# A recommendation tower on one core: look-ups by one-hot products placed in the first two blocks, and another way into the program

## The chip, the cores and the metric

One NeuronCore of a Trainium2 chip runs the whole program. The metric is the device time of one execution in microseconds, the median of the runs. Engines are named as in the profile: PE (TensorE, matmuls), PEld (its weight loads), DVE (VectorE), ACT (ScalarE), POOL (GpSimd) and SP (SyncE, which only issues transfers).

## What is computed

For each of 2048 rows, 40 embedding vectors of 32 numbers are looked up, all 780 pairs of them go through a 32x32 matrix of their own, and the 780 results with 16 dense inputs go through three layers.

```python
e = jnp.stack([tbl_f[ids[:, f]] for f in range(40)], axis=1)      # (2048, 40, 32)
iidx, jidx = jnp.triu_indices(40, k=1)                            # 780 pairs
z = jnp.einsum('bpd,pde,bpe->bp', e[:, iidx, :], bilinear_matrices, e[:, jidx, :])
h = jnp.concatenate([z, dense_ctx], axis=1)                       # 796 columns
h = jnp.maximum(h @ W_top1 + b_top1, 0.0)                         # 512
h = jnp.maximum(h @ W_top2 + b_top2, 0.0)                         # 256
y = h @ W_top3                                                    # (2048, 1)
```

The tables have 1000 to 125000 rows. Everything is float32.

## The kernel before

**Blocks, chunks, units, cycles.** The 2048 rows are cut into five blocks of 256, 512, 512, 512 and 256 (`ROWS`). Four fields make a chunk of 128 partitions, so there are ten chunks; they are taken from chunk 9 down to chunk 0. A unit (a, J) is the product of chunk a with the 16 matrices that join it to chunk J; there are 55, and the units of one a follow one another. A cycle is one unit of a 512-row block, or up to two units of a 256-row block: 32 cycles in blocks 0 and 4, 55 in the others, 229 in all. Blocks begin at cycles 0, 32, 87, 142 and 197.

**One cycle.** `project` multiplies the four fields of chunk a by their matrices into PSUM (U), in two halves. `multiply` on VectorE multiplies each half by chunk J's vectors into `prod`. `sum_up` adds over the 32 numbers by a product with a 0/1 matrix into `bank_z`. U has three places (`U_SLOTS`), for halves and turns alike, so the product of cycle g+1 waits until the first multiply of cycle g is done.

**Where the vectors come from.** 33 fields are gathered by GpSimd from DRAM, 128 rows per indirect transfer, 528 of them, in the order of `TURNS`; TensorE turns a chunk's rows (`turn`) and ScalarE copies them into `x_T`. The seven fields with small tables that make up chunk 9 and three quarters of chunk 0 are looked up by products instead (`look`): a table is held as three bf16 parts, VectorE compares the indices (spread to 125 partitions, `idx_wide`) with row numbers, which gives ones and zeros (`one_hot`), and TensorE multiplies the parts with them into the bank `misc`. A look of one block and group has ten parts (`KC`); group 0 has four fields, group 1 three. The one-hots have four buffers (`ONES`): a one-hot waits until TensorE has used the one four before it.

**The order.** TensorE's loop is written out as passes g = -1 to 228: the product of cycle g+1, the sum of cycle g-1, the parts placed at g (`MISC_AT[g]`, parts of looks and of the previous block's MLP), the turns placed at g (`TURN_AT[g]`). VectorE does the two multiplies of g and then the one-hots of pass g+1. Before the change `shares` spreads these jobs over the block in fixed shares; each of them needs `misc`, so a job begins after ScalarE has copied the one before it. The placed looks (block, group) are in passes:

| look | passes before | passes after |
|---|---|---|
| (0,1) | 16 to 19 | 0 to 3 |
| (1,0) | 25 to 28 | 4 to 7 |
| (1,1) | 60 to 67 | 8 to 11 |
| (2,0) | 77 to 84 | 12 to 15 |
| (2,1) | 115 to 122 | 16 to 19 |
| (3,0) | 132 to 139 | 20 to 23 |
| (3,1) | 170 to 177 | 39 to 43 |
| (4,0) | 187 to 194 | 46 to 49 |
| (4,1) | 213 to 216 | 50 to 53 |

**The opening.** The indices of all rows are turned by TensorE (L619), copied by ScalarE (L410), stored to DRAM and read back 125 times (L280) before the first one-hot; the tables of group 0 are split into three parts by ScalarE and VectorE in turn (L359, L456, L361, L459), then the ten parts of look (0,0) run (L519), then group 1 is split.

Lines of the profile: product L564, multiply L485, sum L581, look matmuls L519, one-hots L469, turns L542, MLP L611, gathers L348, loads of `idx_wide` L280.

Of the kernel before, what the change touches and what calls it, by code (L numbers as in the profile page):

```python
# [125 lines left out]
def shares(o):  # L126

    found = [(("mlp", o - 1, j), ZT, 7) for j in range(H1 // P)] if o else [(None, 0, 28)]
    found.append((("look", o, 1), KC, 8))
    found += [(("mlp", o - 1, j), MLP_DEPTH[j], w) for j, w in ((4, 4), (5, 4), (6, 1))] if o else [(None, 0, 9)]  # L130
    return found + ([(("look", o + 1, 0), KC, 8)] if o + 1 < BLOCKS else [])


for _o in range(BLOCKS):
    _at, _n = 0, FIRST_CYCLE[_o + 1] - FIRST_CYCLE[_o] - 1
    for _job, _parts, _share in shares(_o):
        _cycles = max(1, _share * _n // (NU - 2)) if _job else _share * _n // (NU - 2)
        if _job:
            place(_job, _parts, FIRST_CYCLE[_o] + _at, _cycles)
        _at += _cycles  # L140
    assert _at <= _n
# [3 lines left out]
JOB_PARTS = {job: KC if job[0] == "look" else MLP_DEPTH[job[2]] for job in JOBS}  # L145
LOOK_ORDER = [job[1:] for job in JOBS if job[0] == "look"]
LOOK_PART = {(o, q, k): n * KC + k for n, (o, q) in enumerate(LOOK_ORDER) for k in range(KC)}

# [18 lines left out]
X_SLOTS, R_SLOTS, P_SLOTS, Z_SLOTS, ONES = 13, 12, 6, 10, 4  # L167


def x_slot(o, J):  # L170
    return (o * CHUNKS + CHUNK_OF_STEP.index(J)) % X_SLOTS
# [7 lines left out]
def dlrm_tower(nc, dense_ctx, ids, tables, W_top1, b_top1, W_top2, b_top2, W_top3, bil, out):  # L179
    with ExitStack() as ctx:  # L180
# [11 lines left out]
        idx_f = sb("idx_f", [P, BATCH // P, NL])  # L192
        idx_T = sb("idx_T", [NL, BATCH], F16)
# [6 lines left out]
        x_T = sb("x_T", [P, X_SLOTS, NB])  # L200
        W = sb("W", [P, W_COLS])
# [13 lines left out]
        y = sb("y", [1, NB])  # L215
        dense = sb("dense", [P, SUBS, CF, DIM])
# [16 lines left out]
        idx_f_made, idx_T_full, idx_T_made = sem("idx_f_made"), sem("idx_T_full"), sem("idx_T_made")  # L233
# [9 lines left out]
        z_kept = sem("z_kept")  # L243
# [9 lines left out]

        def last_use(n):

            o, c = divmod(n, CHUNKS)
            return 2 * (CYCLE_OF[(o, UNITS.index((0, CHUNK_OF_STEP[c])))] + 1)

        @block.sync
        def _(sp):  # L260
# [11 lines left out]
            def load_tabs(q):  # L272
                for f in GROUPS[q][1]:
                    sp.dma_start(stage[0:VOCAB[f] // KC, LOOKED.index(f), :],
                                 tables[f].rearrange("(p k) d -> p (k d)", k=KC)).then_inc(tabs_landed[q], 16)
# [20 lines left out]

            sp.wait_ge(stage_zeroed, 1)
            load_tabs(0)
# [56 lines left out]
        def _(act):  # L355
            def split_tabs(q):
                cols = group_cols(q)
                act.wait_ge(tabs_landed[q], 16 * len(GROUPS[q][1]))
                nc.scalar.activation(tabs[:, cols, 0, :], stage[:, cols, :], ACT.Copy).then_inc(hi_split, 1)  # L359
                act.wait_ge(rest_made, q + 1)  # L360
                nc.scalar.activation(tabs[:, cols, 1, :], rest[:, cols, :], ACT.Copy).then_inc(mid_split, 1)  # L361

            def keep_z(o, t):
                act.wait_ge(summed, CYCLE_OF[(o, min(NU, t * UPT + UPT) - 1)] + 1)
                at = o * ZT + t
                if at >= Z_SLOTS:
                    before = (at - Z_SLOTS) // ZT
                    act.wait_ge(mlp_full, before * RESULTS + H1 // P)
# [3 lines left out]
            def keep_turn(o, c):  # L372
                n, N = TURN[(o, c)], ROWS[o]
                at = 2 * (U_USE[("turn", o, c)] % U_SLOTS)
                if o * CHUNKS + c >= X_SLOTS:
                    act.wait_ge(multiplied, last_use(o * CHUNKS + c - X_SLOTS))
                act.wait_ge(turned, n + 1)
                lo, hi = DIM * GATHERED[c][0], DIM * GATHERED[c][-1] + DIM
                nc.scalar.activation(x_T[lo:hi, x_slot(o, CHUNK_OF_STEP[c]), 0:N], U[lo:hi, at, 0:N], ACT.Copy  # L379
                                     ).then_inc(turn_kept, 1)  # L380

            def keep_look(o, q):
                N, (J, fs) = ROWS[o], GROUPS[q]
# [50 lines left out]
        def _(dve):  # L434
            nc.vector.memset(stage[:], 0.0).then_inc(stage_zeroed, 1)
# [10 lines left out]
            nc.vector.memset(select[:], 0.0).then_inc(select_zeroed, 1)
            dve.wait_ge(select_zeroed, 1)
            for s in range(CF):
                at = CF * (UPT - 1) + s
                last = nc.vector.memset(select[s * DIM:(s + 1) * DIM, at:at + 1], 1.0)  # L450
            last.then_inc(constants, 1)

            def split_tabs(q):
                cols = group_cols(q)
                dve.wait_ge(hi_split, q + 1)
# [214 lines left out]
```

## Time and profile before

| | |
|---|---|
| median of 3 runs | 786.74 us (786.16 to 787.06) |
| profiled execution | 788.78 us, span 787.0 us |
| PE busy | 707.5 us, 90% |
| DVE busy | 564.0 us, 72% |
| POOL busy | 512.7 us, 65% |
| ACT busy | 76.2 us, 10% |
| mean granted clock of PE | 0.965 |

The span runs from the first to the last instruction; the profiled execution's own time lies 1.78 us above it. Busy PE time is modelled, so a pass is better judged by the distance between the starts of two products than by busy shares.

### The profile page before, as it was taken

What the parts mean: (1) busy time and instruction counts of PE and PEld (TensorE: products, weight loads), DVE (VectorE), ACT (ScalarE), POOL (GpSimd) and SP (SyncE); (2) the same over time, 40 slices, a digit from 0 to 9 for tenths busy, and PEclk for the clock granted to TensorE, in tenths of its full rate; (3) what the DMA queues carried; (4) which work ended last, traced back from release to release, by engine and by line L of the source; (5) the groups of instructions that cost most, each with busy time, mean ns of one, the idle gap of its engine ahead of it and who ended that gap; (6) DMA issues with size and microseconds to landing.
All of it is one profiled execution on the core that took longest, in us unless ns stands there. A gap on an engine that the chain in (4) does not pass through costs nothing.

```text
span 787.0 us, 18185 instructions
## 1 busy us (share of the span) xinstructions
PE 707.5 (90%) x7942; PEld 275.7 (35%) x7942; DVE 564.0 (72%) x584; ACT 76.2 (10%) x136; POOL 512.7 (65%) x535
## 2 busy tenths in 40 slices
PE   3577678958899999999999999999999999998988
PEld 1344444422232332332233233322233234445445
DVE  3657777636589889667788888677788796557660
ACT  2100010100000010110000100000001101010111
POOL 6777777777777777777777777777777777300000
PEclk8679999979899999999999999999999999999999
DMA  4974212100001101210001001100001001000000
GB/s 79 133 102 106 46 26 40 17 14 13 15 15 15 34 15 25 31 15 14 14 15 30 18 14 26 17 15 15 13 14 24 14 14 15 8 2 2 2 2 2
DMA packets 61369, 20.30 MB, mean 26 GB/s; under 512 B 46348, under 2 KB 60485, under 8 KB 61291
## 3 DMA queue, kind: packets, MB, share of 16 engines
q0 software_dynamic: 16896, 8.68, 8.4%
q1 hardware_dynamic: 44395, 10.46, 7.4%
q8 instruction: 63, 1.03, 0.6%
q14 instruction: 15, 0.12, 0.1%
HBM read 19.07 MB, written 0.04 MB: 24 GB/s over the span
## 4 chain that ended last, share of the span: by engine, by line
PE 62%; POOL 20%; issue 10%; DVE 8%; DMA 1%; ACT 0%; DVEq 0%
PE U L564 22%; POOL rows L348 20%; PE bank_z L581 17%; PE misc L611 14%; DVE prod L485 7%; PE misc L519 4%; PE U L542 3%; PE U L611 2%; DVE ones L469 1%; DMA idx<-in_ids 0%; PE bank_z L589 0%; DMA rows<-in_tbl,idx 0%; ACT h L402 0%; DVEq L478 0%; ACT y L406 0%
## 5 line engine op out<-in xcount | busy, mean ns | idle before, releaser
L485 DVE TENSOR_TENSOR prod<-U,x_T 128x1024 f32<-128x1024 f32 (+1 forms) x458 | 500.1, 1135 | 172.9 <-PE U L564 172.6
L348 POOL DMA_INDIRECT rows<-in_tbl,idx x528 | 511.9, 970 | 163.8 <-issue 160.3
L564 PE MATMUL U<-x_T,W 32*128 32x512 f32 (+1 forms) x2116 | 260.1, 554 | 46.4 <-DVE prod L485 40.8
L581 PE MATMUL bank_z<-prod,select 128*32 128x512 f32 (+1 forms) x2100 | 240.7, 527 | 0.0
L564 PEld LDWEIGHTS U<-x_T,W 32*128 32x128 f32 x2116 | 97.0, 188 | 167.5 <-DVE prod L485 105.6
L611 PE MATMUL misc<-z,W 128*32 128x512 f32 (+1 forms) x952 | 125.5, 533 | 0.0
L581 PEld LDWEIGHTS bank_z<-prod,select 128*32 128x32 f32 x2100 | 48.6, 110 | 157.7 <-DVE prod L485 85.3
L519 PE MATMUL misc<-ones,tabs 125*32 125x512 bf16 (+1 forms) x1050 | 72.7, 354 | 10.9 <-DVE ones L469 10.9
L469 DVE TENSOR_SCALAR ones<-idx_wide,row_of 125x2048 bf16<-125x2048 f16 (+3 forms) x100 | 59.4, 616 | 16.3 <-PE misc L519 13.4
L542 PE MATMUL U<-ident,rows 128*32 128x128 f32 x1056 | 47.5, 287 | 15.1 <-DMA rows<-in_tbl,idx 13.4
L611 PEld LDWEIGHTS misc<-z,W 128*32 128x32 f32 x952 | 35.8, 111 | 59.6 <-issue 56.0
L519 PEld LDWEIGHTS misc<-ones,tabs 125*32 125x32 bf16 x1050 | 37.5, 103 | 53.8 <-issue 36.7
L542 PEld LDWEIGHTS U<-ident,rows 128*32 128x32 f32 x1056 | 36.4, 115 | 34.8 <-issue 28.2
L379 ACT ACTIVATE x_T<-U 128x512 f32<-128x512 f32 (+3 forms) x45 | 22.9, 510 | 237.1 <-PE U L542 230.4
L369 ACT ACTIVATE z<-bank_z 128x512 f32<-128x512 f32 (+1 forms) x35 | 17.9, 512 | 251.2 <-PE bank_z L581 227.7
L611 PE MATMUL misc<-h,W 128*32 128x512 f32 (+3 forms) x272 | 37.8, 539 | 0.0
L399 ACT ACTIVATE h<-misc,b 128x512 f32<-128x512 f32 (+1 forms) x17 | 10.6, 624 | 82.7 <-PE misc L611 82.7
L611 PEld LDWEIGHTS misc<-h,W 128*32 128x32 f32 (+1 forms) x272 | 10.1, 109 | 21.6 <-issue 20.4
L611 PE MATMUL U<-z,W 128*32 128x256 f32 x168 | 11.5, 379 | 0.0
L619 PE MATMUL U<-ident,idx_f 128*7 128x128 f32 x32 | 6.2, 385 | 5.0 <-DVE idx_f L442 5.0
L402 ACT ACTIVATE h<-misc,b 128x512 f32<-128x512 f32 (+1 forms) x8 | 5.1, 634 | 45.2 <-PE misc L611 45.2
L456 DVE TENSOR_TENSOR prod<-prod,tabs 128x1280 f32<-128x1280 f32 (+1 forms) x2 | 2.7, 1326 | 9.0 <-ACT tabs L359 9.0
(35 smaller groups left out, 60.7 us busy)
## 6 DMA issues: line engine op xcount, KB each, us to landing
rows<-in_tbl,idx POOLq DMA_INDIRECT x528, 2.4
idx_wide<-idx_rows SPq DMA_DIRECT2D x3, 500.0 KB
idx_wide<-idx_rows SPq DMA_DIRECT2D x3, 375.0 KB
prod<-in_tbl SPq DMA_DIRECT2D x4, 156.2 KB
W<-in_W_top SPq DMA_DIRECT2D x1, 512.0 KB
idx_wide<-idx_rows SPq DMA_DIRECT2D x2, 250.0 KB
prod<-in_tbl SPq DMA_DIRECT2D x3, 125.0 KB
idx_wide<-idx_rows SPq DMA_DIRECT2D x2, 187.5 KB
```

Source lines behind the costliest of these rows:

```text
L348: nc.gpsimd.indirect_dma_start(out=rows[:, n % R_SLOTS, t, f, :], out_offset=None, in_=tables[field][:, :], in_offset=bass.IndirectOffsetO ...
L369: nc.scalar.activation(z[:, at % Z_SLOTS, 0:ROWS[o]], bank_z[:, 0:ROWS[o]], ACT.Copy).then_inc(z_kept, 1)
L379: nc.scalar.activation(x_T[lo:hi, x_slot(o, CHUNK_OF_STEP[c]), 0:N], U[lo:hi, at, 0:N], ACT.Copy).then_inc(turn_kept, 1)
L399: done = nc.scalar.activation(h1[:, j, 0:N], bank[:, 0:N], ACT.Relu, bias=b1[:, j:j + 1])
L469: nc.vector.tensor_scalar(ones[:, n % ONES, 0:len(fs), 0:N], idx_wide[q][:, :, 0:N], row_of[0:KP, k:k + 1], None, ALU.is_equal).then_inc(o ...
L485: last = nc.vector.tensor_tensor(prod[:, (2 * g + h) % P_SLOTS, 0:R, m * N:(m + n) * N].rearrange("p r (m n) -> p r m n", m=n), U[:, at:at ...
L519: last = nc.tensor.matmul(misc[f * DIM:(f + 1) * DIM, 0:N], tabs[0:KP, LOOKED.index(field), part, k * DIM:(k + 1) * DIM], ones[:, n % ONES ...
L542: last = nc.tensor.matmul(U[f * DIM:(f + 1) * DIM, at, t * P:(t + 1) * P], rows[:, n % R_SLOTS, t, f, :], ident[:], start=True, stop=True, ...
L564: last = nc.tensor.matmul(U[:, at + r % 2, m * N:(m + 1) * N], W[r * DIM:(r + 1) * DIM, at_W:at_W + P], x_T[r * DIM:(r + 1) * DIM, x_slot( ...
L581: last = nc.tensor.matmul(bank_z[r * DIM:(r + 1) * DIM, 0:N], sel, prod[:, (2 * g + r // 2) % P_SLOTS, r % 2, m * N:(m + 1) * N], start=(k ...
L611: last = nc.tensor.matmul(res, lhs, rhs, start=(t == 0), stop=(t == depth - 1), skip_group_check=True)
L619: last = nc.tensor.matmul(U[0:NL, t // SUBS, t % SUBS * P:(t % SUBS + 1) * P], idx_f[:, t, :], ident[:], start=True, stop=True, skip_group ...
```

## The change

Five things change.

- **Placing.** `place` now takes a list of jobs and spreads their parts over a stretch by weight. All looks stand in passes 0 to 23 and 39 to 53; block 0's MLP stands in passes 32 to 45, that of blocks 1 to 3 over the whole next block.
- **Opening.** The first block's indices of group 0 are spread to 125 partitions by eight products with a half-precision identity, without DRAM, and copied by ScalarE; four one-hots come before the table split; tables are split in two halves each; the store of the turned indices moves to ScalarE's queue; the `dense` and W1 memsets come after the second split.
- **Storage.** The results of the looks get a place of their own for every block (`x_look`), and `x_T` is a ring of 10 slots for the other eight chunks (13 for all ten before). A multiply over two units is one instruction only where both chunks are in the ring.
- **z.** A slot of `z` is free again after the last layer-1 product that reads it (`z_read`), not after all of layer 1.
- **SP's queue.** The loads of `idx_wide` stand between the loads of W and behind those of W1, and all of them before the later loads of `dense`.

```diff
+RINGED = [J for J in CHUNK_OF_STEP if J not in [a for a, _ in GROUPS]]
...
-def place(job, parts, first, cycles):
-    JOBS.append(job)
-    for i in range(parts):
-        MISC_AT[first + i * cycles // parts].append(job + (i,))
...
+def place(jobs, first, last):
+
+    weight = {job: 3 * NB if job[0] == "look" else 4 * ROWS[job[1]] for job in jobs}
+    total = sum(weight[job] * depth(job) for job in jobs)
+    done = 0
+    for job in jobs:
+        JOBS.append(job)
+        for i in range(depth(job)):
+            MISC_AT[first + done * (last - first) // total].append(job + (i,))
+            done += weight[job]
...
+place([("look", 0, 1), ("look", 1, 0), ("look", 1, 1), ("look", 2, 0), ("look", 2, 1), ("look", 3, 0)],
+      0, FIRST_CYCLE[1] * 3 // 4)
+place(mlp_jobs(0, range(4)) + [("look", 3, 1)] + mlp_jobs(0, range(4, RESULTS)) + [("look", 4, 0), ("look", 4, 1)],
+      FIRST_CYCLE[1], FIRST_CYCLE[1] + 22)
+for _o in range(2, BLOCKS):
+    place(mlp_jobs(_o - 1), FIRST_CYCLE[_o], FIRST_CYCLE[_o + 1] - 1)
...
-X_SLOTS, R_SLOTS, P_SLOTS, Z_SLOTS, ONES = 13, 12, 6, 10, 4
+X_SLOTS, R_SLOTS, P_SLOTS, Z_SLOTS, ONES = 10, 12, 6, 10, 4
...
+            load_wide(2, 0)
+            for c in range(8, CHUNKS):
                 load_W(c)
             sp.wait_ge(W1_zeroed, 1)
             for t, row, at, n in W1_LOADS:
                 sp.dma_start(W1[row:row + n, t, :], W_top1[at:at + n, :]).then_inc(mlp_loaded, 16)
+            load_wide(2, 1)
...
+                for h in range(2):
+                    nc.scalar.activation(tabs[0:KP, fs, 0, tab_cols(h)], stage[0:KP, fs, tab_cols(h)], ACT.Copy
+                                         ).then_inc(hi_split, 1)
...
+            act.wait_ge(wide_full, 1)
+            nc.scalar.activation(idx_wide[0][:, :, 0:ROWS[0]].rearrange("p (b s) n -> p b s n", s=2),
+                                 U[0:KP, 4:6, :].rearrange("p b (s n) -> p b s n", s=2), ACT.Copy
+                                 ).then_inc(wide_made, 1)
+            split_tabs(0)
...
+            dve.wait_ge(row_of_f_made, 1)
+            for k in range(ONES):
+                one_hot(0, 0, k)
             split_tabs(0)
-            dve.wait_ge(row_of_f_made, 1)
-            for k in range(KC):
+            for k in range(ONES, KC):
                 one_hot(0, 0, k)
...
+            split_tabs(1)
+            nc.vector.memset(dense[:], 0.0).then_inc(dense_zeroed, 1)
             nc.vector.memset(W1[:], 0.0).then_inc(W1_zeroed, 1)
-            split_tabs(1)
...
+                elif j == H1 // P - 1:
+                    last.then_inc(z_read, 1)
...
+            for s in range(CF):
+                for t in range(ROWS[0] // P):
+                    last = nc.tensor.matmul(U[0:KP, 4 + s // 2, (s % 2 * (ROWS[0] // P) + t) * P:][:, 0:P],
+                                            idx_h[:, t, s:s + 1].to_broadcast([P, KP]), ident_h[:],
+                                            start=True, stop=True, skip_group_check=True)
+            last.then_inc(wide_full, 1)
```

VectorE at the end of the opening, before the change (`ones` are the one-hots, `prod<-prod,tabs` the table split, `prod<-U,x_T` the multiplies):

```order
L469 TENSOR_SCALAR ones<-idx_wide,row_of 125x4x256 x10
L496 MEMSET W 128x3584
L456 TENSOR_TENSOR prod<-prod,tabs 128x960
L459 TENSOR_TENSOR tabs<-prod,tabs 128x3x320
L485 TENSOR_TENSOR prod<-U,x_T 128x2x256
L485 TENSOR_TENSOR prod<-U,x_T 128x256
L485 TENSOR_TENSOR prod<-U,x_T 128x1024 x4
```

The same place after the change:

```order
L496 TENSOR_TENSOR tabs<-prod,tabs 125x3x160 x2
L550 MEMSET dense 128x512
L551 MEMSET W 128x3584
L509 TENSOR_SCALAR ones<-idx_wide,row_of 125x3x256 x3
L530 TENSOR_TENSOR prod<-U,x_look 128x2x256
L530 TENSOR_TENSOR prod<-U,x_look 128x256
L509 TENSOR_SCALAR ones<-idx_wide,row_of 125x3x256 x2
L530 TENSOR_TENSOR prod<-U,x_look 128x2x256
L530 TENSOR_TENSOR prod<-U,x_T 128x2x256
```

One-hots of look (0,1) now stand in front of the first multiply and between the cycles from there on, three and two in turn, and the multiplies of a pair with chunk 9 are cut in two.

TensorE in block 2 at passes 114 to 116, before the change (L564 product, L581 sum, L519 look matmuls, L611 MLP):

```order
L564 MATMUL U<-x_T,W 128x512 x4
L581 MATMUL bank_z<-prod,select 32x512 x4
L611 MATMUL misc<-z,W 32x512 x4
L564 MATMUL U<-x_T,W 128x512 x4
L581 MATMUL bank_z<-prod,select 32x512 x3
L519 MATMUL misc<-ones,tabs 32x512 x18
L564 MATMUL U<-x_T,W 128x512 x4
L581 MATMUL bank_z<-prod,select 32x512 x4
L519 MATMUL misc<-ones,tabs 32x512 x9
```

And passes 114 to 117 after it (L619 product, L636 sum, L666 MLP):

```order
L619 MATMUL U<-x_T,W 128x512 x4
L636 MATMUL bank_z<-prod,select 32x512 x4
L666 MATMUL misc<-z,W 32x512 x4
L619 MATMUL U<-x_T,W 128x512 x4
L636 MATMUL bank_z<-prod,select 32x512 x3
L666 MATMUL misc<-z,W 32x512 x4
L619 MATMUL U<-x_T,W 128x512 x4
L636 MATMUL bank_z<-prod,select 32x512 x4
L666 MATMUL misc<-z,W 32x512 x4
L619 MATMUL U<-x_T,W 128x512 x4
L636 MATMUL bank_z<-prod,select 32x512 x4
L619 MATMUL U<-x_T,W 128x512 x4
```

Look (2,1) is gone from here; a pass carries one part of block 1's MLP or none.

## Rows read from the trace of the kernel before

**Rows 1.** The page's chain that ended last, shares by engine.

```profile
PE 62%; POOL 20%; issue 10%; DVE 8%; DMA 1%; ACT 0%; DVEq 0%
```

**Rows 2.** The chain in order of time, 195 to 225: start, duration, what.

```profile
210.12 2.26 DMA rows<-in_tbl,idx
```

**Rows 3.** Stretches: length, busy PE, PEld, DVE, ACT, POOL, clock, DMA share, GB/s.

```profile
115.63:221.44 105.81, 87.36 (x989) 34.44 (x989) 63.89 (x63) 7.09 (x13) 80.16 (x85) 0.89 0.13 20
221.44:320.76 99.32, 95.59 (x964) 31.53 (x965) 89.27 (x89) 8.81 (x16) 75.90 (x77) 1.00 0.14 23
```

**Rows 4.** Timeline of PE, passes 16 and 19: start, duration, engine, line, operation.

```profile
84.05 1.16 PE L564 MATMUL U<-x_T,W 32*128 32x256 f32 x16 [0.60 <-DVE prod L485]
...
96.92 1.17 PE L564 MATMUL U<-x_T,W 32*128 32x256 f32 x16 [1.14 <-DVE prod L485]
```

**Rows 5.** Timeline of PE, products of passes 60, 68 and 69.

```profile
240.99 1.14 PE L564 MATMUL U<-x_T,W 32*128 32x512 f32 x8 [0.22 <-DVE prod L485]
...
265.64 1.14 PE L564 MATMUL U<-x_T,W 32*128 32x512 f32 x8
...
268.25 1.14 PE L564 MATMUL U<-x_T,W 32*128 32x512 f32 x8
```

**Rows 6.** Timeline of DVE in pass 16; in brackets idle time and its releaser.

```profile
86.58 0.48 DVE L469 TENSOR_SCALAR ones<-idx_wide,row_of 125x768 bf16<-125x768 f16 x1 [2.29 <-PE misc L519]
```

**Rows 7.** Timeline of all engines, opening: first one-hots, first multiply, pass 0.

```profile
21.43 2.64 DVE L469 TENSOR_SCALAR ones<-idx_wide,row_of 125x1024 bf16<-125x1024 f16 x6 [2.81 <-DMA idx_wide<-idx_rows]
...
34.40 1.02 DVE L485 TENSOR_TENSOR prod<-U,x_T 128x512 f32<-128x512 f32 x2
...
35.57 2.11 PE L564 MATMUL U<-x_T,W 32*128 32x256 f32 x16 [5.69 <-DVE prod L485]
```

**Rows 8.** Timeline of PE, products of passes 26, 27 and 28.

```profile
122.16 0.71 PE L564 MATMUL U<-x_T,W 32*128 32x256 f32 x8 [0.79 <-DVE prod L485]
...
126.08 1.16 PE L564 MATMUL U<-x_T,W 32*128 32x256 f32 x16 [1.34 <-DVE prod L485]
...
130.97 1.16 PE L564 MATMUL U<-x_T,W 32*128 32x256 f32 x16 [0.78 <-DVE prod L485]
```

**Rows 9.** Timeline of PE, block 2's turn of chunk 6, passes 107 and 108.

```profile
380.75 1.08 PE L542 MATMUL U<-ident,rows 128*32 128x128 f32 x32
...
384.68 1.14 PE L564 MATMUL U<-x_T,W 32*128 32x512 f32 x8
...
387.61 1.14 PE L564 MATMUL U<-x_T,W 32*128 32x512 f32 x8
```

**Rows 10.** Timeline of PE, products of passes 76, 77, 78 and 85.

```profile
287.63 1.14 PE L564 MATMUL U<-x_T,W 32*128 32x512 f32 x8
...
290.68 1.14 PE L564 MATMUL U<-x_T,W 32*128 32x512 f32 x8
...
294.04 1.14 PE L564 MATMUL U<-x_T,W 32*128 32x512 f32 x8
...
314.94 1.14 PE L564 MATMUL U<-x_T,W 32*128 32x512 f32 x6
```

**Rows 11.** Timeline of PE, products of passes 209, 210, 213 and 217.

```profile
701.75 1.16 PE L564 MATMUL U<-x_T,W 32*128 32x256 f32 x16
...
705.56 0.71 PE L564 MATMUL U<-x_T,W 32*128 32x256 f32 x8
...
715.35 1.16 PE L564 MATMUL U<-x_T,W 32*128 32x256 f32 x16
...
733.59 1.26 PE L564 MATMUL U<-x_T,W 32*128 32x256 f32 x16
```

**Rows 12.** Timeline of SP, 40 to 80: the loads of W1.

```profile
48.05 25.88 SPq L316 DMA_DIRECT2D W<-in_W_top  x67
```

**Rows 13.** Timeline of POOL: a gather beside a one-hot; chunk 6's last, block 2.

```profile
294.00 1.38 POOL L348 DMA_INDIRECT rows<-in_tbl,idx  x1 [0.30 <-issue]
...
378.24 0.94 POOL L348 DMA_INDIRECT rows<-in_tbl,idx  x1 [0.30 <-issue]
```

More of the change, by code:

```diff
@@ L108 @@
 GROUP_OF_STEP = {CHUNK_OF_STEP.index(a): q for q, (a, _) in enumerate(GROUPS)}
+RINGED = [J for J in CHUNK_OF_STEP if J not in [a for a, _ in GROUPS]]
+LOOK_COL = {(o, J): sum(ROWS[:o]) * len(GROUPS) + ROWS[o] * q for o in range(BLOCKS) for q, (J, _) in enumerate(GROUPS)}
 MLP_DEPTH = [ZT] * (H1 // P) + [H1 // P] * (H2 // P) + [H2 // P]
@@ L144 @@
 JOB = {job: n for n, job in enumerate(JOBS)}
-JOB_PARTS = {job: KC if job[0] == "look" else MLP_DEPTH[job[2]] for job in JOBS}
+JOB_PARTS = {job: depth(job) for job in JOBS}
 LOOK_ORDER = [job[1:] for job in JOBS if job[0] == "look"]
 LOOK_PART = {(o, q, k): n * KC + k for n, (o, q) in enumerate(LOOK_ORDER) for k in range(KC)}
+assert len(LOOK_ORDER) == len(GROUPS) * BLOCKS
 TURN_AT = {g: [] for g in range(-1, G)}
@@ L165 @@
 U_USE = {user: n for n, user in enumerate(U_USERS)}
-X_SLOTS, R_SLOTS, P_SLOTS, Z_SLOTS, ONES = 13, 12, 6, 10, 4
+X_SLOTS, R_SLOTS, P_SLOTS, Z_SLOTS, ONES = 10, 12, 6, 10, 4
+assert all(sum(m[0] == "look" for m in ms) <= ONES for ms in MISC_AT.values())
 def x_slot(o, J):
-    return (o * CHUNKS + CHUNK_OF_STEP.index(J)) % X_SLOTS
+    return (o * len(RINGED) + RINGED.index(J)) % X_SLOTS
 def turned_with(slot, n):
@@ L200, in dlrm_tower @@
         x_T = sb("x_T", [P, X_SLOTS, NB])
+        x_look = sb("x_look", [P, BATCH * len(GROUPS)])
         W = sb("W", [P, W_COLS])
@@ L270, in load_W, with load_tab @@
                                      ).then_inc(W_landed[c], 16)
[L272 to L275, printed above, removed]
+            def load_tab(q, f):
+                sp.dma_start(stage[0:VOCAB[f] // KC, LOOKED.index(f), :],
+                             tables[f].rearrange("(p k) d -> p (k d)", k=KC)).then_inc(tabs_landed[q], 16)
             def load_wide(o, q):
@@ L366, in keep_z @@
                 if at >= Z_SLOTS:
-                    before = (at - Z_SLOTS) // ZT
-                    act.wait_ge(mlp_full, before * RESULTS + H1 // P)
+                    earlier, part = divmod(at - Z_SLOTS, ZT)
+                    if part < ZT - 1:
+                        act.wait_ge(z_read, earlier * (ZT - 1) + part + 1)
+                    else:
+                        act.wait_ge(mlp_full, earlier * RESULTS + H1 // P)
                 nc.scalar.activation(z[:, at % Z_SLOTS, 0:ROWS[o]], bank_z[:, 0:ROWS[o]], ACT.Copy
@@ L446, in _ @@
[L446 to L451, printed above, removed]
-            def split_tabs(q):
-                cols = group_cols(q)
-                dve.wait_ge(hi_split, q + 1)
-                nc.vector.tensor_tensor(rest[:, cols, :], stage[:, cols, :], tabs[:, cols, 0, :], ALU.subtract
-                                        ).then_inc(rest_made, 1)
-                dve.wait_ge(mid_split, q + 1)
-                nc.vector.tensor_tensor(tabs[:, cols, 2, :], rest[:, cols, :], tabs[:, cols, 1, :], ALU.subtract
-                                        ).then_inc(low_split, 1)
+            dve.wait_ge(ids_loaded, 16)
@@ L465, in one_hot @@
                 if k == 0:
-                    dve.wait_ge(wide_landed[q], 16 * (o + 1))
+                    if o == 0 and q == 0:
+                        dve.wait_ge(wide_made, 1)
+                    else:
+                        dve.wait_ge(wide_landed[q], 16 * (o + q))
                 if n >= ONES:
@@ L478, in multiply @@
                 dve.wait_ge(U_made, 2 * g + h + 1)
-                slots = [x_slot(o, UNITS[k][1]) for k in ks]
+                Js = [UNITS[k][1] for k in ks]
                 m = 0
@@ L482, in multiply @@
                     n = 1
-                    while m + n < len(ks) and slots[m + n] == slots[m] + n:
+                    while (m + n < len(ks) and Js[m] in RINGED and Js[m + n] in RINGED
+                           and x_slot(o, Js[m + n]) == x_slot(o, Js[m]) + n):
                         n += 1
+                    if n > 1:
+                        xs = x_T[:, x_slot(o, Js[m]):x_slot(o, Js[m]) + n, 0:N]
+                    else:
+                        xs = x_of(o, Js[m]).unsqueeze(1)
                     last = nc.vector.tensor_tensor(
```

147 lines of the change are left out of this document (82 added, 65 removed).

## The prediction

> **What bounds the kernel now.** I read the page's chain first, then the chain by time, then the engines stage by stage, then TensorE's timeline pass by pass. A pass is one turn of TensorE's loop: the product of cycle g+1, the sum of cycle g-1, the parts of looks or MLP placed at g, the turn placed at g. Every pass opens with a product (L564), so the distance between two such rows is the cost of a pass.
>
> The chain gives 62% to TensorE and 20% to the gathers of GpSimd [rows 1]. By time the 20% is one stretch: the chain is gathers until a landing at 210.12 [rows 2], that of block 1's chunk 6, then TensorE with VectorE, and never gathers again. So there are two halves. Up to pass 53 (221.44) TensorE and VectorE wait for rows: from 115.63 to 221.44 TensorE is busy 87 of 106 us and VectorE 64. From 221.44 to 320.76 it is 96 of 99 and 89 of 99 [rows 3]. In the first half work looks free, in the second it is paid; the change moves look-ups from the second to the first.
>
> The question is what a look-up costs when packed. In the packed form (2.5 parts a pass) three passes over 256 rows take 84.05 to 96.92, 4.29 each [rows 4]. In the spread form (one part a pass) a whole look, eight passes and a turn, takes 240.99 to 265.64, and the pass after it, without a look, 2.61 [rows 5]. TensorE's work does not explain 4.29. VectorE's row does: a one-hot at 86.58 came after 2.29 us idle, released by TensorE's look matmuls [rows 6]. There are four one-hot buffers. With two or three parts in each pass, the last one-hot for pass g+1 needs a buffer that TensorE empties in pass g, behind that pass's product and sum, and the next multiply queues behind this one-hot on VectorE. The product of the next pass needs that multiply. So product, sum, a look part, a one-hot and a multiply follow one another in a ring, where normally only product and multiply do. With one part a pass the buffer was emptied long before.
>
> **The change part by part.** The profiled execution took 788.78, 1.78 more than its span of 787.0, and stands 2.04 over the median of the three runs (786.74). All terms are differences against its span, put on the median.
>
> *Opening.* The first indices no longer go through DRAM: a product with the identity, one copy on ScalarE, then four one-hots before the table split. Before, the first one-hot starts at 21.43, the first multiply at 34.40 and pass 0 at 35.57 [rows 7]. Working the new order forward from the same durations (index products done near 7, copied at 8, tables split near 13, ten look parts until 18.5, second split until 22, dense and W1 memsets until 25.5, three one-hots) puts the first multiply at 26.6 and pass 0 at 27.8: 8 us earlier. Bounds 4 and 11: the landing of the tables and the split in halves have no row. GpSimd starts from the same index load, so its gathers gain nothing.
>
> *Passes 0 to 52, filled.* Six looks stand in passes 0 to 23. Three two-unit passes over 256 rows at 4.29 make 12.9. Ten two-unit passes of four fields over 512 take the row 126.08 to 130.97, 4.89 [rows 8]: 48.9. Five of three fields over 512 have no row; between 4.29 and 4.89 I take 4.7, since a look part takes TensorE about as long: 23.5. Six single-unit passes take 3.92 in their row, 122.16 to 126.08 [rows 8]; with the lighter fields among them I take 3.8: 22.8. Seven turns, 0.8 each, between half and all of the 1.08 of a 512-row turn [rows 9]: 5.6. Together 113.7.
> Passes 24 to 31 carry no part: five at 2.61, three single ones at about 1.7 (half the sum, half the product), two turns: 20.
> Passes 32 to 45 carry all of the MLP of block 0 and look (3,1), up to four parts each. Fourteen at 2.61 make 36.5; 27 MLP parts beyond the first of a pass at 0.44, the difference between the two-part pass 287.63 to 290.68 and 2.61 [rows 10, 5]: 11.9; four packed look passes at 2.1 extra: 8.4; four turns: 4.3. Six times a result ends and the next begins in one pass; there is one bank (misc), so TensorE waits for ScalarE's copy. No row shows that; between nothing and 0.9 each I take 0.7: 4.2. Sum 65.
> Passes 46 to 52 hold (4,0) and (4,1), over 256 rows: 7 at 4.29 and a turn, 31.
> After the opening the first products are slow (2.11 at pass 0 against 1.16 [rows 7, 4]); I keep 2 us for that.
> 113.7 + 20 + 65 + 31 + 2 = 231.7; from 27.8, pass 53 starts at 259.5 instead of 221.44: **38 us later**.
>
> *What the rest gains.* From pass 53 on there are no look-ups. Three spread looks of three fields took 24.65 each against 8 x 2.61 + 1.08 = 21.96: 2.7 each, 8.1. Two of four fields, 290.68 to 314.94 = 24.26 against 20.88 [rows 10]: 3.4 each, 6.8. Look (4,0), of half the columns: between nothing and 2.7, I take 1. Look (4,1) was packed: 715.35 to 733.59 = 18.24 [rows 11] for four passes of 2.61 and a turn of about 1: 6.8. The MLP of blocks 1 to 3 is spread over whole blocks: in block 4, 17 passes carry two parts now and 7 will. A second part costs 0.89 (3.81 against 2.92), a first one 0.31 (2.92 against 2.61) [rows 11, 9, 5]: ten times 0.58 is 5.8 at most, since single-unit passes give less; I take 4, and 1 for blocks 2 and 3. Multiplies whose pair contains chunk 9 or 0 are now cut in two, 8 passes in block 4, about 0.06 a half: -1. **26.7 us gained.** The other new waits (ten slots for x, `z_read` for z) are met blocks ahead and cost nothing while the schedule keeps its order. On SP the third wide index load of group 1 now stands behind the 67 loads of W1, 25.88 us of issue [rows 12]; by the passes above they end near 92 and the one-hots need it near 100, so nothing, or up to 3 us.
>
> *Gathers.* They leave the path. The turn of chunk 6 of block 2 starts at 380.75, 1.56 after its last gather (378.24 + 0.94) [rows 9, 13]: now they are just in time. Afterwards TensorE comes there near 411. A gather beside a one-hot takes 1.38 instead of 0.94 [rows 13]; five more looks' one-hots ahead of this gather, each costing GpSimd some 0.05 to 0.25, delay it by 3 to 10 us, which 30 us of lateness cover.
>
> The sum: 38.0 - 26.7 = +11.3, so **798.0** against 786.74 (about 800 in a profiled execution).
>
> The Trainium skill ("SBUF — State Buffer", section "Who interferes with whom") says that `tensor_scalar` can enter a two-port mode and that the second of VectorE and GpSimd to issue then fully blocks, which speaks against moving one-hots into the stretch that the gathers pace. The trace agrees in kind, with 1.38 against 0.94. Taken at its word it is the third rival below.
>
> **The rivals.**
> *Hidden after all (faster).* The ring does not close: one-hots run further ahead and a packed pass costs near 3.36, as the two-part pass 290.68 to 294.04 did [rows 10], whose buffers were free. 35 packed passes would then save some 44 us, pass 53 would start near 215, and the gathers would pace the kernel until block 2's chunk 6: 6.6 us later than now for the one-hots moved ahead of it, with 2.7 + 3.4 + 2.7 + 1 + 6.8 + 4 = 20.6 still to gain behind it and 1.5 lost for MLP parts moved behind it: 774. For it: VectorE is only 60% busy from 115.63 to 221.44. Against it: all three 4.29 passes and the idle row. It decides where packed passes average below 4.3, since 11 us over 35 passes is 0.3. 0.12.
> *The slow clock stays.* In the packed passes TensorE idles over 1 us each; the granted clock averages 0.89 from 115.63 to 221.44 [rows 3]. If each of the nine looks had one pass at half speed, with product, sum and parts 1.7 longer, that is +15: 813. Against it: the packed passes 84.05 to 96.92 ran products of 1.16 throughout. 0.07.
> *Gathers blocked whole.* If each of some 60 one-hots moved ahead of block 2's chunk 6 held a gather for its full 0.5 to 0.8 us, that turn would come near 420, 9 us behind TensorE: 807. 0.03.
> *The two halves cancel* (opening and packed passes at their good ends): within 1.6 us of 786.7. 0.05.
>
> **How the numbers follow.** My forecast, slower by the ring, has 0.73; its own range, from the opening (+4, -3), the bank waits (+1, -4), the three-field passes (+-2) and the gains (+-3), is 790 to 806. The range for 8 in 10 is 785 to 809: it leaves out the hidden case and the worst of the slow clock. The measurement tells 0.2%, 1.6 us, from no change. Slower: 0.73 + 0.07 + 0.03 = 0.83; same 0.05; faster 0.12.
>
> **What would show it.** Right: pass 0 near 28, passes 4 to 23 at 4.7 to 4.9, pass 53 near 258, no gather in the chain after block 0, VectorE idle before one-hots for TensorE over 40 us in all, the turn of block 2's chunk 6 some 25 us behind its gather, blocks 2 and 3 at about 164 us each. Wrong: packed passes near 3.4, or turns in block 2 that start 1.5 us after their gathers.

## The result, and the profile after

Slower: 813.18 us, the median of 8 runs (809.94 to 816.91), against 787.17 (8 runs, 786.16 to 788.15). The ratio is 1.0329, 95% interval 1.0305 to 1.0352. The forecast was 798.0, its range 785 to 809: the sign was right, the time is 15 us above the forecast and 4 above the range. The profiled execution took 814.82, with a span of 812.9.

Line numbers move with the change: the product of a pass is L619 (was L564), the multiply L530, the sum L636, the look matmul L574, the one-hot L509, the turn L597, the MLP L666, the gather L377, the wide index load L303, the loads of W1 L347.

The chain by engine, which answers to [rows 1], has no gather left in it:

```profile
PE 67%; DVE 17%; issue 6%; SPq 5%; DMA 3%; ACT 1%; DVEq 0%
```

What is new there is SP with 5%; the DMAs have 3% instead of 1%. The stages, which answer to [rows 3] (length; busy PE, PEld, DVE, ACT, POOL; clock; DMA share; GB/s): passes 0 to 23, passes 24 to 52, block 2, block 3.

```profile
28.87:157.22 128.35, 92.32 (x1385) 51.56 (x1385) 85.39 (x119) 8.70 (x20) 98.73 (x97) 0.91 0.40 70
157.22:272.17 114.95, 94.79 (x1304) 42.38 (x1301) 74.91 (x91) 11.30 (x22) 87.01 (x92) 1.00 0.11 17
364.88:529.32 164.44, 156.01 (x1429) 45.27 (x1429) 124.24 (x111) 14.26 (x23) 124.22 (x133) 1.00 0.10 15
529.32:693.22 163.90, 155.51 (x1428) 45.28 (x1428) 123.89 (x111) 14.04 (x23) 110.37 (x117) 1.00 0.09 13
```

The working had 115.7 for passes 0 to 23 (113.7 and 2 for slow first products), 116 for passes 24 to 52, and 164 for each of the blocks. Three of the four are right to about 1 us. Most of what is missing lies in the first stage, 12.6 us.

The packed passes of that stage are what was forecast. Products of passes 4 to 6, TensorE (start, duration, operation, in brackets idle time before and its releaser):

```profile
48.50 1.16 PE L619 MATMUL U<-x_T,W 32*128 32x256 f32 x16 [1.81 <-DVE prod L530]
54.09 1.16 PE L619 MATMUL U<-x_T,W 32*128 32x256 f32 x16 [1.48 <-DVE prod L530]
59.04 1.16 PE L619 MATMUL U<-x_T,W 32*128 32x256 f32 x16 [1.49 <-DVE prod L530]
```

They lie 5.59 (with a turn) and 4.95 apart; forecast were 4.7 to 4.9, and about 0.8 for a turn. But then come passes 15 to 20, of which these four, the same view:

```profile
98.95 1.16 PE L619 MATMUL U<-x_T,W 32*128 32x256 f32 x16 [0.78 <-DVE prod L530]
114.66 2.10 PE L619 MATMUL U<-x_T,W 32*128 32x256 f32 x16 [12.23 <-DVE prod L530]
121.91 1.16 PE L619 MATMUL U<-x_T,W 32*128 32x256 f32 x16 [0.30 <-DVE prod L530]
...
137.43 1.95 PE L619 MATMUL U<-x_T,W 32*128 32x256 f32 x16 [2.12 <-DVE prod L530]
```

Pass 15 takes 15.71 us, 12.23 of them idle for a multiply. VectorE in that stretch shows what the multiply stood behind:

```profile
98.72 1.22 DVE L530 TENSOR_TENSOR prod<-U,x_T 128x1024 f32<-128x1024 f32 x1
110.43 1.82 DVE L509 TENSOR_SCALAR ones<-idx_wide,row_of 125x1536 bf16<-125x1536 f16 x3 [10.49 <-DMA idx_wide<-idx_rows]
112.17 2.33 DVE L530 TENSOR_TENSOR prod<-U,x_T 128x1024 f32<-128x1024 f32 x2
```

The first one-hots of look (2,1) waited 10.49 us for their indices, and the multiplies of the next pass queued behind them. SP's queue says why the indices were late:

```profile
49.94 2.84 SPq L291 DMA_DIRECT2D W<-_L_rec_bilinear_matrices  x3
62.80 0.26 SPq L303 DMA_DIRECT2D idx_wide<-idx_rows  x1
63.11 12.54 SPq L291 DMA_DIRECT2D W<-_L_rec_bilinear_matrices  x8
75.69 26.68 SPq L347 DMA_DIRECT2D W<-in_W_top  x67
102.42 0.30 SPq L303 DMA_DIRECT2D idx_wide<-idx_rows  x1
```

The load was issued at 102.42, as soon as the 67 loads of W1 were, and the chain has its transfer until the one-hots could start:

```profile
102.42 7.99 DMA idx_wide<-idx_rows
```

The clock follows. Windows over pass 15, pass 16, passes 17 to 19 and pass 20 (columns as above):

```profile
98.95:114.66 15.71, 3.48 (x65) 2.15 (x65) 5.22 (x7) 1.26 (x3) 11.76 (x13) 0.75 0.60 123
114.66:121.91 7.25, 6.95 (x60) 3.33 (x60) 2.34 (x5) 0.00 (x0) 5.71 (x6) 0.59 0.15 30
121.91:137.43 15.52, 11.46 (x173) 6.54 (x174) 13.09 (x17) 1.95 (x4) 11.86 (x13) 1.00 0.22 38
137.43:144.10 6.67, 5.82 (x72) 3.00 (x72) 2.69 (x5) 0.00 (x0) 5.41 (x5) 0.74 0.10 15
```

With TensorE busy 3.48 of 15.71 us the clock fell, and pass 16 ran mostly at the lower of its two levels: 7.25 us, with a product of 2.10 against 1.16. Pass 20 did so too, in part, behind passes at full clock; why it did is open.

The opening, with rows that answer to [rows 7]: first one-hots and pass 0, from the timelines of VectorE and TensorE.

```profile
6.96 1.68 DVE L509 TENSOR_SCALAR ones<-idx_wide,row_of 125x1024 bf16<-125x1024 f16 x4 [2.40 <-ACT idx_wide L443]
```

```profile
28.87 2.11 PE L619 MATMUL U<-x_T,W 32*128 32x256 f32 x16 [8.25 <-DVE prod L530]
```

Pass 0 starts at 28.87 instead of 35.57: 6.7 us earlier, forecast were 8. Of the waits in all (us, times, longest), these two carry the argument:

```profile
DVE ones L509 <- PE misc L574: 48.1, 36, 4.9
DVE ones L509 <- DMA idx_wide<-idx_rows: 10.5, 1, 10.5
```

The gathers left the path by more than was forecast. Block 2's chunk 6 (chunks of gathers and turns are counted, here as in the prediction, in the order in which they are taken, from 0; in the numbering that goes down from 9 it is chunk 3) has its last gather, and its turn, at

```profile
381.92 0.94 POOL L377 DMA_INDIRECT rows<-in_tbl,idx  x1 [0.30 <-issue]
```

```profile
423.37 1.06 PE L597 MATMUL U<-ident,rows 128*32 128x128 f32 x32
```

40.5 us apart, where it was 1.56 before [rows 9, 13] and some 25 forecast.

From pass 53 (272.17) to the end of the span are 540.7 us; before, from 221.44 [rows 3] to 787.0, they were 565.6. That is 24.9 gained of the 26.7 forecast. Added up, passes 0 to 23 are 12.6 over the working, passes 24 to 52 1.0 under it, the opening is 1.1 late and the later gains are 1.8 short. That makes 14.5 us, of the 14.6 between the span forecast (787.0 + 11.3) and the span of 812.9.

### The profile page after: what moved, and what is told of

Read it like the earlier page. It is cut to its first block, busy times and chain, and to the rows that moved or that the text cites. A ratio compares the mean times of both kernels' runs of the same rounds, so it can differ in the third digit from the quotient of the medians.

```text
span 812.9 us, 18200 instructions
## 1 busy us (share of the span) xinstructions
PE 699.1 (86%) x7934; PEld 270.9 (33%) x7934; DVE 569.7 (70%) x621; ACT 77.5 (10%) x141; POOL 510.8 (63%) x535
## 4 chain that ended last, share of the span: by engine, by line
PE 67%; DVE 17%; issue 6%; SPq 5%; DMA 3%; ACT 1%; DVEq 0%
PE U L619 30%; PE bank_z L636 16%; DVE prod L530 16%; PE misc L666 14%; SPq L347 3%; PE misc L574 3%; PE U L597 2%; DMA idx_wide<-idx_rows 2%; PE U L666 2%; SPq L291 2%; DMA prod<-in_tbl 1%; DVE ones L509 1%; PE bank_z L644 0%; DVE W L551 0%; ACT h L432 0%
## 5 line engine op out<-in xcount | busy, mean ns | idle before, releaser
L377 POOL DMA_INDIRECT rows<-in_tbl,idx x528 | 510.0, 966 | 163.6 <-issue 160.3
L530 DVE TENSOR_TENSOR prod<-U,x_T 128x1024 f32<-128x1024 f32 (+1 forms) x380 | 403.6, 1100 | 108.0 <-PE U L619 107.9
L619 PE MATMUL U<-x_T,W 32*128 32x512 f32 (+1 forms) x1696 | 206.3, 551 | 83.8 <-DVE prod L530 82.4
L636 PE MATMUL bank_z<-prod,select 128*32 128x512 f32 (+1 forms) x2100 | 238.6, 522 | 0.0
L619 PEld LDWEIGHTS U<-x_T,W 32*128 32x128 f32 x1696 | 78.1, 187 | 198.3 <-DVE prod L530 122.3
L530 DVE TENSOR_TENSOR prod<-U,x_look 128x1024 f32<-128x1024 f32 (+1 forms) x110 | 103.0, 966 | 46.5 <-PE U L619 46.5
L666 PE MATMUL misc<-z,W 128*32 128x512 f32 (+1 forms) x952 | 120.3, 530 | 1.8 <-ACT h L432 1.8
L509 DVE TENSOR_SCALAR ones<-idx_wide,row_of 125x2048 bf16<-125x2048 f16 (+3 forms) x100 | 60.6, 627 | 61.2 <-PE misc L574 48.1
L636 PEld LDWEIGHTS bank_z<-prod,select 128*32 128x32 f32 x2100 | 48.3, 109 | 156.0 <-DVE prod L530 84.2
L574 PE MATMUL misc<-ones,tabs 125*32 125x512 bf16 (+1 forms) x1050 | 69.8, 359 | 5.7 <-DVE tabs L496 5.1
L619 PE MATMUL U<-x_look,W 32*128 32x512 f32 (+1 forms) x420 | 51.1, 544 | 12.5 <-DVE prod L530 11.5
L666 PEld LDWEIGHTS misc<-z,W 128*32 128x32 f32 x952 | 34.9, 110 | 49.4 <-issue 38.6
L574 PEld LDWEIGHTS misc<-ones,tabs 125*32 125x32 bf16 x1050 | 37.5, 104 | 35.5 <-issue 9.6
L597 PE MATMUL U<-ident,rows 128*32 128x128 f32 x1056 | 43.6, 273 | 0.0
L597 PEld LDWEIGHTS U<-ident,rows 128*32 128x32 f32 x1056 | 34.7, 110 | 19.8 <-issue 17.3
L666 PE MATMUL misc<-h,W 128*32 128x512 f32 (+3 forms) x272 | 38.1, 540 | 3.3 <-ACT x_look L423 1.3
L416 ACT ACTIVATE x_T<-U 128x512 f32<-128x512 f32 (+1 forms) x40 | 20.4, 511 | 188.1 <-PE U L597 166.9
L619 PEld LDWEIGHTS U<-x_look,W 32*128 32x128 f32 x420 | 19.0, 183 | 47.2 <-DVE prod L530 37.8
L432 ACT ACTIVATE h<-misc,b 128x512 f32<-128x512 f32 (+1 forms) x17 | 10.6, 625 | 107.1 <-PE misc L666 107.1
L666 PEld LDWEIGHTS misc<-h,W 128*32 128x32 f32 (+1 forms) x272 | 9.7, 108 | 21.8 <-issue 13.3
L666 PE MATMUL U<-z,W 128*32 128x256 f32 x168 | 11.5, 379 | 0.0
```

Of the source, the lines that this page charges most:

```text
L377: nc.gpsimd.indirect_dma_start(out=rows[:, n % R_SLOTS, t, f, :], out_offset=None, in_=tables[field][:, :], in_offset=bass.IndirectOffsetO ...
L416: nc.scalar.activation(x_of(o, J)[lo:hi, :], U[lo:hi, at, 0:N], ACT.Copy).then_inc(turn_kept, 1)
L509: nc.vector.tensor_scalar(ones[:, n % ONES, 0:len(fs), 0:N], idx_wide[q][:, :, 0:N], row_of[0:KP, k:k + 1], None, ALU.is_equal).then_inc(o ...
L530: last = nc.vector.tensor_tensor(prod[:, (2 * g + h) % P_SLOTS, 0:R, m * N:(m + n) * N].rearrange("p r (m n) -> p r m n", m=n), U[:, at:at ...
L574: last = nc.tensor.matmul(misc[f * DIM:(f + 1) * DIM, 0:N], tabs[0:KP, LOOKED.index(field), part, k * DIM:(k + 1) * DIM], ones[:, n % ONES ...
L597: last = nc.tensor.matmul(U[f * DIM:(f + 1) * DIM, at, t * P:(t + 1) * P], rows[:, n % R_SLOTS, t, f, :], ident[:], start=True, stop=True, ...
```

## The experiments

The rows above name a suspect, not its price: the late load might have hidden behind something else, and the slow clock might belong to the packed passes. Seven kernels ask three things: what the load cost, whether the ring of one-hot buffers makes packed passes long, and what the parts of the change are worth alone. On the chip of the first four the kernel before took 787.46 (17 runs), on that of the last three 787.21 (11 runs).

**1. The index load ahead of W1.** An edit of SP's order alone:

```diff
             for c in range(8, CHUNKS):
                 load_W(c)
+            load_wide(2, 1)
             sp.wait_ge(W1_zeroed, 1)
             for t, row, at, n in W1_LOADS:
                 sp.dma_start(W1...)
-            load_wide(2, 1)
```

> The changed kernel with one line moved: the third load of idx_wide of group 1 stands before the 67 loads of W1 instead of behind them. Theory A (the part of the slowdown that the prediction missed is VectorE's 10.5 us wait for this load, and the slow clock that follows it in passes 16 and 20): the wait is gone, passes 15 and 16 take 4.7 to 4.9 each, pass 53 starts near 258, time 798 to 801. Theory B (the packed passes themselves are dearer than priced, and another transfer or wait takes the place of this one): at least 808.

Measured: 801.24 (798.36 to 803.33), ratio 1.0181 (1.0162 to 1.0201). That is theory A's place, 0.2 above its upper end and 12 us under the kernel after. Pass 15 now takes 5.67 us, turn included, and pass 16 takes 4.82 (columns as above):

```profile
96.20:101.87 5.67, 3.47 (x65) 2.13 (x65) 5.29 (x7) 1.26 (x3) 4.16 (x5) 1.00 0.34 88
```

and the two stages up to pass 53, which in the kernel after were 128.35 at a clock of 0.91 and 114.95:

```profile
27.63:140.59 112.96, 87.35 (x1385) 49.56 (x1385) 85.96 (x119) 8.70 (x20) 86.80 (x86) 0.98 0.43 79
140.59:255.70 115.11, 94.80 (x1305) 42.39 (x1301) 74.28 (x91) 11.30 (x22) 87.37 (x92) 1.00 0.10 17
```

The slow passes 16 and 20 are gone with the wait: packed passes as such run at full clock, 1.00 from pass 4 to pass 23. Pass 16 stood directly behind the wait. Pass 20 came three passes at full clock later, and that it followed from the wait is not shown. The two profiled executions differ by 16.5 us (814.82 and 798.36), the medians by 11.9. Of the profiles' difference 10.0 lie in pass 15, 2.4 in pass 16, 1.7 in pass 20 and 1.5 in passes 0 to 3. The profile of experiment 1 is its fastest run, at a mean clock of 0.994 where its other runs have 0.987 to 0.989, so the price of the load is better taken from the medians. No wait for an index load is left, while the wait for TensorE's look matmuls is nearly as it was:

```profile
DVE ones L509 <- PE misc L574: 43.0, 35, 3.2
```

**2. And a fifth one-hot buffer.** On top of experiment 1:

```diff
-X_SLOTS, R_SLOTS, P_SLOTS, Z_SLOTS, ONES = 10, 12, 6, 10, 4
+X_SLOTS, R_SLOTS, P_SLOTS, Z_SLOTS, ONES = 10, 10, 6, 10, 5
```

> As e1_wide_first, and five one-hot buffers instead of four (and ten places for gathered rows instead of twelve, to pay for the memory). Theory A (a ring through the fourth one-hot buffer sets the packed pass: product, sum, look part, one-hot, multiply one after another): packed passes over 512 rows fall from 4.9 to 3.7 to 4.0, pass 53 starts near 230, then the gathers pace block 2 again up to chunk 6, time 775 to 780, faster than before. Theory B (a packed pass is as long as the work in it, on VectorE or TensorE): no change against e1_wide_first, within 3 us.

Measured: 782.49 (780.81 to 783.41), ratio 0.993 (0.9911 to 0.9949): 19 us under experiment 1, and 2.5 short of theory A. The two row buffers fewer pay for the memory; what they do alone was not tried. The ring is what makes packed passes long: VectorE's wait for TensorE's look matmuls all but disappears, and the miss stands beside it.

```profile
DVE ones L509 <- DMA idx_wide<-idx_rows: 6.6, 1, 6.6
...
DVE ones L509 <- PE misc L574: 2.2, 9, 0.5
```

Products of passes 14 to 16, of four fields over 512 rows, are 4.03 and, with a turn, 4.11 apart, where experiment 1 has 4.89 and 5.67:

```profile
88.62 1.16 PE L619 MATMUL U<-x_T,W 32*128 32x256 f32 x16
92.65 1.16 PE L619 MATMUL U<-x_T,W 32*128 32x256 f32 x16
96.76 1.16 PE L619 MATMUL U<-x_T,W 32*128 32x256 f32 x16 [0.65 <-DVE prod L530]
```

The faster passes reach look (3,0) sooner, and now its index load is the one that is late behind W1. Pass 53 starts at 240.15, where theory A had it near 230, and the gathers do not pace block 2. Experiment 7 tests the load.

**3. The second stretch over 52 passes.** On experiment 1, with four buffers:

```diff
-      FIRST_CYCLE[1], FIRST_CYCLE[1] + 22)
+      FIRST_CYCLE[1], FIRST_CYCLE[1] + 52)
```

> As e1_wide_first with four buffers, but the second group of jobs (MLP of block 0, looks (3,1), (4,0), (4,1)) spread over 52 passes of block 1 instead of 22. Theory A (packing beyond one part a pass is what costs, whatever its place): pass 53 starts near 226, some 32 us earlier than in e1_wide_first, block 1 ends near 325, the gathers pace block 2's chunk 6, time 775 to 780. Theory B (look-ups cost the same wherever they stand, so that only the looks in block 0 count): pass 87 as in e1_wide_first near 350, time 797 to 801.

Measured: 777.72 (777.26 to 779.07), ratio 0.988 (0.9862 to 0.9897), as theory A has it. The same work, placed thinner, costs 23.5 us less than experiment 1. From pass 24 to 53 it took 85.16 instead of 115.11, with a part of the work now behind pass 53:

```profile
142.96:228.12 85.16, 79.48 (x991) 32.55 (x987) 63.29 (x66) 8.31 (x16) 64.44 (x69) 1.00 0.08 15
```

Its chain is gathers up to block 3's chunk 6, a block further than expected, whose landing releases a turn:

```profile
POOL 53%; PE 24%; issue 18%; DVE 3%; DMA 1%; ACT 0%; DVEq 0%
```

```profile
547.85 2.26 DMA rows<-in_tbl,idx
550.24 1.08 PE U L597 x32
```

The share of 53% does not mean that faster gathers would gain much: TensorE's waits for gathers are 0.5 us in all, so the two arrive there together.

**4. The opening and the storage.** The new opening and the new storage (with `z_read` and the cut multiplies), with the placing and the order of SP as they are before the change (the lines on SP are left out here):

```diff
-place([("look", 0, 1), ("look", 1, 0), ...], 0, FIRST_CYCLE[1] * 3 // 4)
...
+for _o in range(BLOCKS):
+    for _job, _parts, _share in shares(_o):
+        ...
+            place(_job, _parts, FIRST_CYCLE[_o] + _at, _cycles)
```

> The new opening and the new storage (x_look, z_read, halves) with the placing of before, and the later index loads on SP in the order of before. Theory A (up to 210 us the gathers pace the kernel, so an opening that is 7 us shorter is covered by them): pass 0 near 28, pass 53 within 2 us of the 221.4 of before, time 785 to 789, no difference. Theory B (the opening is on the path): 778 to 781.

Measured: 785.25 (784.8 to 787.01, 12 runs), ratio 0.9973 (0.9962 to 0.9983): 2.2 us faster than before. That lies in theory A's range, though its "no difference" is not quite right: the interval leaves out 1. Pass 0 starts at 25.80, 9.8 us earlier than before, but pass 53 at 219.51, only 1.9 earlier. GpSimd gathers no sooner, so TensorE meets the gathers in its early turns (the turns of block 0's chunks 3 and 5, and all waits of turns for gathers):

```profile
40.11 1.08 PE L592 MATMUL U<-ident,rows 128*32 128x128 f32 x16 [2.93 <-DMA rows<-in_tbl,idx]
...
60.01 1.08 PE L592 MATMUL U<-ident,rows 128*32 128x128 f32 x16 [3.63 <-DMA rows<-in_tbl,idx]
```

```profile
PE U L592 <- DMA rows<-in_tbl,idx: 18.9, 7, 5.3
```

Before, that wait was 13.4 us in 3 times.

**5. The kernel before with five buffers.** The edit of experiment 2, alone, in the kernel before (its rows buffers go from 12 to 10 too).

> The kernel before with a fifth one-hot buffer (two rows buffers fewer, to fit), nothing else. Theory A, that the packed passes are long because the ring of four one-hots goes round against TensorE's program order: the packed one-hots of passes 209 to 217 are then made earlier, their passes fall from 4.29 us towards 3.4 us, and the time is 782.5 to 785.5 us, 2 to 5 us under before. Theory B, that VectorE's work itself is the bound of those passes: no change, 786.5 to 788.5 us.

Measured: 783.09 (782.46 to 783.72), ratio 0.9951 (0.9939 to 0.9962): theory A, in the kernel in which the 4.29 us were read. Passes 213 to 217 of [rows 11] are now

```profile
714.64 1.16 PE L564 MATMUL U<-x_T,W 32*128 32x256 f32 x16
717.72 1.16 PE L564 MATMUL U<-x_T,W 32*128 32x256 f32 x16
721.10 1.16 PE L564 MATMUL U<-x_T,W 32*128 32x256 f32 x16 [0.57 <-DVE prod L485]
725.26 1.16 PE L564 MATMUL U<-x_T,W 32*128 32x256 f32 x16 [0.57 <-DVE prod L485]
728.01 1.16 PE L564 MATMUL U<-x_T,W 32*128 32x256 f32 x16
```

13.37 us from the first to the last, against 18.24.

**6. Spread, and five buffers.** Experiments 2 and 3 together.

> The index load ahead of the W1 loads, a fifth one-hot buffer and the second stretch over 52 passes, all three. Theory A, that with the looks out of the way the gathers of the embedding rows set when block 2 can start: no more than 2 us under the run with the spread alone, 775.5 to 779 us, with the turn of block 2's chunk 6 now waiting on its gather. Theory B, that the shorter packed passes still add up: about 10 us under the spread alone, 766 to 770 us.

Measured: 777.89 (775.41 to 778.18), ratio 0.9886 (0.9871 to 0.99). Theory A in the number: what the fifth buffer saves is not to be had where the gathers set the pace. TensorE waits for gathers 11.0 us in four times, against 0.5 in experiment 3. The late index load of look (3,0), 5.8 us here, still stands ahead of the last of these waits; a kernel with all three edits and experiment 7's was not run. The place was off: block 2's chunk 6 is turned without a wait, and the last gather in the chain is block 1's, of chunk 7 (chain in order of time):

```profile
233.12 5.49 DMA rows<-in_tbl,idx
```

**7. Five buffers, and block 3's first index load ahead of W1 too.** On top of experiment 2:

```diff
             sp.wait_ge(W1_zeroed, 1)
+            load_wide(3, 0)
             for t, row, at, n in W1_LOADS:
...
-            for o in range(3, BLOCKS):
-                load_wide(o, 0)
-                load_wide(o, 1)
+            load_wide(3, 1)
+            load_wide(4, 0)
+            load_wide(4, 1)
```

> The run with five one-hot buffers, and in it the first index load of block 3 also put ahead of the 67 W1 loads (SP then waits with them until the one-hots of block 2's first look are made). Theory A, that an index load on SP behind the W1 loads is what holds VectorE: the wait of 6.6 us on it in that run goes, and the time falls from 782.5 to between 775 and 778 us. Theory B, that the load is late for another reason (its buffer is freed late): 781 to 784 us.

Measured: 775.18 (774.13 to 776.15), ratio 0.9854 (0.984 to 0.9868): theory A, and the fastest kernel of the study, 1.5% under the kernel before. On SP, the two index loads and their waits, then W1:

```profile
73.98 15.20 SPq L303 DMA_DIRECT2D idx_wide<-idx_rows  x2
89.23 27.06 SPq L349 DMA_DIRECT2D W<-in_W_top  x67
```

VectorE waits for no index load. Passes 0 to 23, with their looks, take 98.54 us, where the kernel after takes 128.35:

```profile
28.12:126.66 98.54, 89.23 (x1385) 50.06 (x1385) 84.34 (x119) 8.68 (x20) 75.74 (x75) 0.94 0.49 88
```

Left there, behind the opening, are a wait of 3.90 us for the gathers of block 0's chunk 4, in pass 4, and pass 5 behind it, nearly all at the lower clock (0.53; 6.21 us, its product 2.11). Experiments 2 and 6 show the same after other waits: behind waits of 4.48 and 6.78 us in the one, and of 4.17, 6.01 and 3.93 in the other, the next product takes 2.08 to 2.11 us.

## Why the prediction was right in sign and wrong in time

**The step that failed** is the last sentence of the gains: the third wide index load of group 1 stands "behind the 67 loads of W1 ... they end near 92 and the one-hots need it near 100, so nothing, or up to 3 us". The need was right: VectorE had finished the multiply ahead of these one-hots at 99.94. The supply was not. The W1 loads ended at 102.37, because they began at 75.69: SP stood idle from 52.78 to 62.80 at the index load of look (2,0), whose buffer look (1,0) still held, and the eight loads of W behind that took 12.54 us. And the load takes 7.99 us from issue to use, which the sentence left out. 10.4 us late at the issue and 8 of landing, less the 8 of slack that were counted on, make 10.4 of the 10.5 seen. Neither omission alone would have cost much, by an estimate from these rows. Without the 10.02 us idle on SP the W1 loads end at 92.35 and the load is usable near 100.4, half a us behind VectorE; with that idle time but no landing it is usable at 102.42, 2.5 behind. Together they use up the slack and 10.5 us more. Then the clock fell. Experiment 1 takes out the load's place alone, and with it 11.9 us of the 15 that were missing. The 3 us left were not followed further; that kernel's own runs spread over 5, from 798.4 to 803.3.

**Opening**: forecast 8 us earlier, measured 6.7, within its bounds of 4 to 11.

**Packed passes and the ring**: right in size (112.96 us for passes 0 to 23 in experiment 1, against 115.7 in the working) and in cause. The cause was only argued from one idle row; experiments 2 and 5 show it, in both kernels. One count was off by one: six two-unit passes of three fields and five single-unit passes stand there, not five and six, worth 0.9 us.

**Passes 24 to 52 and the later gains**: 114.95 against 116, and 24.9 against 26.7. The waits for the bank, which no row had shown (six times 0.7), are seven, of 0.59 to 1.28 and 4.8 in all.

**Gathers**: off the path, as forecast. Block 2's chunk 6 was gathered 3.7 us later than before (382.86 against 379.18), inside the 3 to 10 given, and 40 us of lateness covered it. Five looks of ten one-hots were moved ahead of it, 50 and not the "some 60" of the rival. 3.7 us for 50 is 0.07 each, where each takes 0.5 to 0.8; in experiments 1, 3, 6 and 7, which move the same 50, that gather ends 1.1 to 4.7 us later than before. That the second engine fully blocks, as the Trainium skill ("SBUF — State Buffer", section "Who interferes with whom") has it for instructions in a two-port mode, the trace does not bear out here, and the rival built on it fell. Whether the one-hots run in such a mode no trace shows.

**The rivals.** "The slow clock stays" gives 813, and 813 was measured, but not by its mechanism: it wanted a slow pass in each of nine looks, and behind the opening two passes were slow, the first of them after a wait that the rival did not have. "Hidden after all" fell for the reason given, four buffers; with a fifth and the index loads in time the kernel takes 775, close to that rival's 774. The condition that turns it on was thus a constant of the kernel. That the numbers agree is in part luck: pass 53 then starts at 230.82, 25 us earlier than in experiment 1, where the rival had some 44 saved and 215. Nor do the gathers pace that kernel up to block 2's chunk 6. TensorE waits for them 3.90 us in block 0 and 0.46 in block 3.

**The range** did not hold because the SP term's upper end, 3 us, was no bound, and the terms from which the range was made do not name it. It came from a difference of two estimated times. Bounded by the rows, with no slack at all from the start of the W1 loads, it could be their 25.88 us [rows 12] and a landing.

## What to carry to other kernels

When a transfer is moved behind other issues on a queue, follow that queue from its last wait on, issue by issue, and add the landing, as one does for the engine that needs the data; a term of "nothing, because it is early enough" deserves both clocks written out. A packed schedule needs more buffers between two engines than one turn of the loop fills, or each turn contains a round trip: for 2.5 parts a turn four were too few and five did. And where gathers pace a kernel, work moved away from the other engines buys only the distance to the gathers.

## What was not expected of the hardware

Issues on SP differ widely in cost: the 67 loads of W1 take 26.68 us, 0.40 each, and the eight loads of W ahead of them 12.54, 1.57 each. They differ in size among other things: the eight move 128 to 156 KB each, the 67 at most 54. Which property makes the difference was not tried.

A gather can be held up where one-hots follow straight on a memset. In the kernel after, on GpSimd and on VectorE:

```profile
24.69 2.87 POOL L377 DMA_INDIRECT rows<-in_tbl,idx  x1 [0.30 <-issue]
```

```profile
23.56 3.04 DVE L551 MEMSET W<- 128x3584 f32 x1 [0.70 <-issue]
26.52 1.29 DVE L509 TENSOR_SCALAR ones<-idx_wide,row_of 125x768 bf16<-125x768 f16 x3
```

The same memset, at 27.33 in the kernel before, had no one-hots behind it and ran beside two gathers of 0.94 us, of which the first:

```profile
27.75 0.94 POOL L348 DMA_INDIRECT rows<-in_tbl,idx  x1 [0.30 <-issue]
```

The memset by itself does not lengthen a gather. In experiment 4, with no one-hots behind it either, the gather across its end (at 24.12) takes 0.94 too. In the kernel after and in experiments 1, 2, 3, 6 and 7 three one-hots stand right behind the memset; one gather in each takes 1.58 to 2.87 and ends about 0.25 us before the last of the three does. Why it is 2.87 in two of these kernels and near 1.6 in the other four stays open.
